# Four bias rows spread in another way, V columns loaded early, a new order of the steps, and the last root on ScalarE

## What was changed

1. `wm` is gone: the products of the identity with itself at the start and after `tx.1`.
2. b1 is loaded as two rows, split into hi and lo on ScalarE and VectorE (new step `bs`), and spread by two fp32r products a half, in place of one float32 product. b2 and a are no longer spread by TensorE: a DMA writes each to all 128 partitions. A step `br.2` remains, which halves b2 on ScalarE. The SP queue waits for the split of b1 before it loads adj.
3. The first piece of W1 is issued by the SP queue, no longer by ScalarE's.
4. The V columns of W_qkv are loaded by themselves, early and split as pieces 10 and 11; before, they were cut out of the whole rows of W_qkv, which are still loaded for q and k. There are 24 weight steps, before there were 26.
5. For the last tile ScalarE takes the square root, with its function's table called for ahead of it, and VectorE the reciprocal. The normalisation of tile 6 moves from VectorE to ScalarE.
6. Every step of `SCHEDULE` has a new place.

```diff
-h.0 wm.0 wm.1 S.0 br.0 hd.0 w.0 xb.0 rs1.0 br.1 tx.0 txe.0 txe.1 tx.1 wm.2 w.1 br.2 ya.0 yb.0 ya.1 ya.2 w.2 w.3 ya.3 h.1 relu.0 st1.0 yb.1
-yb.2 yb.3 relu.1 br.3 xb.1 tx.2 st1.1 txe.2 hd.1 wc.0 S.1 y1.2 w.4 w.5 gs.0 bv.0 txe.3 tx.3 t2.0 xb.2 bv.1 t2e.0 bv.2 w.6 y1.3 bv.3 w.7 t2.1
...
+h.0 bs.0 hd.0 S.0 w.0 br.0 txe.0 br.1 tx.0 w.1 txe.1 tx.1 w.2 w.3 h.1 ya.0 ya.1 yb.0 ya.2 relu.0 st1.0 relu.1 ya.3 gs.0 yb.1 st1.1 yb.2 yb.3
+S.1 tx.2 txe.2 hd.1 bv.0 wc.0 rs1.0 t2.0 w.4 txe.3 bv.1 gs.1 w.5 tx.3 bv.2 br.2 w.6 bv.3 w.7 t2e.0 y1.2 t2.1 rs1.1 t2e.1 y1.3 w.8 xb.0 bv.4
...
+V_COLUMNS = ap["L3_Wqkv"].rearrange("(k p) (h i d) -> i p k h d", p=P, i=3, d=DHEAD)[2]
+    for i, k in enumerate((slice(0, 2), slice(2, 4))):
+        pieces.append((V_COLUMNS[:, k], raw2[i], Vh[:, k, :], Vl[:, k, :], None))
...
         load_x(0)
+        load_weights(sp, 0)
         load_x(1)
...
+        sp.dma_start(b2_all, ap["L0_b2"].partition_broadcast(P)).then_inc(bias_in, 16)
+        sp.dma_start(wa_all[:, :], ap["L1_a"].partition_broadcast(P)).then_inc(bias_in, 16)
         wait_rests(sp, W1_PIECES)
         for i in range(W2_PIECES, FIRST + 2):
             load_weights(sp, i)
+        sp.wait_ge(b1_split, 2)
         sp.dma_start(An[:, :, :], ap["adj"][:, :, :]).then_inc(adj_in, 16)
...
-        for row, name, n in ((b1_all, "L0_b1", DH), (b2_all, "L0_b2", D), (wa_all, "L1_a", D)):
-            act.dma_start(row[0:1, 0:n], ap[name].rearrange("(o n) -> o n", o=1)).then_inc(rows_in, 16)
-        load_weights(act, 0)
+        act.dma_start(b1_rows, ap["L0_b1"].rearrange("(o n) -> o n", o=2)).then_inc(rows_in, 16)
...
+            if step == "bs":
+                act.wait_ge(rows_in, 16)
+                act.wait_ge(consts_ok, 3)
+                act.copy(row_of, ident[0:2, 0:2])
+                act.copy(b1_hi, b1_rows).then_inc(b1_split, 1)
...
+        act.wait_ge(consts_ok, 4)
+        act.activation(eps_of[:, 1:2], eps_of[:, 0:1], ACT.Sqrt)
+        act.wait_ge(rs5, 2 * TILES)
+        act.activation(Z[0], Z[0], ACT.Identity, bias=col(CH - 2, SHIFT), scale=col(CH - 2, RS)).then_inc(x4_ok, 1)
+        act.wait_ge(mv5, 2 * TILES)
+        act.activation(col(CH - 1, VE), col(CH - 1, MV + 1), ACT.Sqrt, bias=eps_of[:, 0:1]).then_inc(ve, 1)
...
+                dve.wait_ge(ve, 5 * TILES)
+                dve.reciprocal(col(c, RS), col(c, VE)).then_inc(rs5, 1)
...
-            if step == "br":
-                pe.wait_ge(rows_in, 3 * 16)
-                row = (b1_all[0:1, 0:D], b1_all[0:1, D:DH], b2_all[0:1, :], wa_all[0:1, :])[t]
-                pe.matmul(BR_HOME[t], ones[0:1, 0:1].to_broadcast([1, P]), row, start=True, stop=True).then_inc(rows_ps, 1)
+            if step == "br" and t < 2:
+                alone(b1_split, 2)
+                for i, row in enumerate((b1_hi, b1_lo)):
+                    mm = pe.matmul(BR_HOME[t], row_of[:, t:t + 1].to_broadcast([2, P]), row, start=i == 0, stop=i == 1)
+                mm.then_inc(rows_ps, 1)
...
-            if step == "wm":
-                for k in range(3 if t else 8):
-                    pe.matmul(psA[3][:, 0:P], ident[:, :], ident[:, :], start=True, stop=True)
```

More of the change, by code:

```diff
@@ L42 @@
 MASKED = 2.0 ** 100
-POOL_RESTS = range(8, 22)
+POOL_RESTS = range(8, 20)
 SCHEDULE = [(step, int(index)) for step, index in (entry.split(".") for entry in """
-h.0 wm.0 wm.1 S.0 br.0 hd.0 w.0 xb.0 rs1.0 br.1 tx.0 txe.0 txe.1 tx.1 wm.2 w.1 br.2 ya.0 yb.0 ya.1 ya.2 w.2 w.3 ya.3 h.1 relu.0 st1.0 yb.1
-yb.2 yb.3 relu.1 br.3 xb.1 tx.2 st1.1 txe.2 hd.1 wc.0 S.1 y1.2 w.4 w.5 gs.0 bv.0 txe.3 tx.3 t2.0 xb.2 bv.1 t2e.0 bv.2 w.6 y1.3 bv.3 w.7 t2.1
-gs.1 rs1.1 ra.0 t2e.1 y2.0 w.8 bv.4 rs1.2 rs1.3 relu.2 rs2.0 wa.0 relu.3 u.0 rs2.1 w.9 y2.1 t2.2 st1.2 gs.2 st1.3 z1.0 xb.3 rs2.2 p.0 gs.3
@@ L51 @@
[L51 to L62, removed]
@@ L63 @@
-x4.5 av.7 z4.6 wo.6 wo.7 z4.7 x4.6 x4.7 rs5.7
+h.0 bs.0 hd.0 S.0 w.0 br.0 txe.0 br.1 tx.0 w.1 txe.1 tx.1 w.2 w.3 h.1 ya.0 ya.1 yb.0 ya.2 relu.0 st1.0 relu.1 ya.3 gs.0 yb.1 st1.1 yb.2 yb.3
+S.1 tx.2 txe.2 hd.1 bv.0 wc.0 rs1.0 t2.0 w.4 txe.3 bv.1 gs.1 w.5 tx.3 bv.2 br.2 w.6 bv.3 w.7 t2e.0 y1.2 t2.1 rs1.1 t2e.1 y1.3 w.8 xb.0 bv.4
+rs1.2 relu.2 y2.0 ra.0 wa.0 y2.1 t2.2 xb.1 u.0 w.9 st1.2 relu.3 t2.3 sb.0 rs1.3 y2.2 sb.1 z1.0 st1.3 gs.2 gs.3 rs2.0 t3.0 y2.3 rs2.1 t3.1
+xb.2 p.0 rs2.2 u.1 sb.2 t2e.2 xb.3 f.0 z1.1 x1.0 p.1 t2e.3 xb.4 u.2 x1.1 f.1 y3.0 rs3.0 rs2.3 t3.2 tx.4 y3.1 z1.2 rs3.1 p.2 x1.2 t3e.0 t3e.1
@@ new lines @@
+f.2 z2.0 t3e.2 rs3.2 y1.4 tx.5 txe.4 u.3 z1.3 x2.0 z2.1 xb.5 sb.3 y3.2 p.3 w.10 x1.3 rs1.4 f.3 u.4 t3.3 w.11 y1.5 y3.3 z2.2 rs1.5 txe.5 tx.6
+t3e.3 x2.1 t2.4 relu.4 st1.4 rs3.3 gs.4 txe.6 relu.5 st1.5 x2.2 y1.6 t2.5 tx.7 z2.3 t2e.4 u.5 y2.4 x2.3 gs.5 txe.7 xb.6 relu.6 xb.7 st1.6
+z1.4 gs.6 t2e.5 rs1.6 rs2.4 y1.7 t2.6 p.4 rs1.7 relu.7 w.12 w.13 rs2.5 x1.4 st1.7 t2e.6 z1.5 gs.7 u.6 sb.4 y2.5 f.4 p.5 w.14 t2e.7 z1.6 w.15
+p.6 f.5 x1.5 rs2.6 t2.7 y2.6 sb.5 u.7 w.16 x1.6 y2.7 t3.4 sb.6 z1.7 t3e.4 f.6 t3.5 rs2.7 w.17 rs3.4 p.7 w.18 y3.4 z2.4 t3.6 rs3.5 t3e.5 x1.7
@@ new lines @@
+rs3.6 f.7 sb.7 m0.0 t3e.6 z2.5 t3e.7 y3.5 z2.6 t3.7 x2.4 y3.6 m0.1 x2.5 y3.7 rs3.7 w.19 z2.7 x2.6 rs4.0 g0.0 x2.7 m0.2 w.20 w.21 g0.1 g0.2
+m1.0 m0.3 w.22 m1.1 w.23 m1.2 rs4.1 g0.3 g1.0 g1.1 m2.0 b3.0 rs4.2 b3.1 m1.3 g1.2 za.0 g2.0 m2.1 b3.2 z3.0 g1.3 b3.3 x3.0 m2.2 z3.1 g2.1
+m2.3 x3.1 g2.2 xp.0 xp.1 z3.2 x3.2 bo.0 g2.3 z3.3 cm.0 x3.3 qk.0 xp.2 xp.3 s.0 sm.0 s.1 sm.1 qk.1 v.0 v.1 ta.0 s.2 ta.1 s.3 av.0 v.2 av.1
+bo.1 wo.0 z4.0 bo.2 sm.2 sm.3 rs4.3 wo.1 m0.4 z4.1 x4.0 v.3 ta.2 m0.5 bo.3 g0.4 ta.3 av.2 g0.5 av.3 m1.4 wo.2 x4.1 rs5.0 g1.4 m1.5 z4.2
@@ L64 @@
+rs5.1 z4.3 rs5.2 wo.3 m2.4 m0.6 m0.7 g1.5 g0.6 g0.7 m2.5 b3.4 g2.4 b3.5 z3.4 rs4.4 m1.6 rs4.5 rs4.6 m1.7 b3.6 cm.1 z3.5 x3.4 g2.5 x4.2 g1.6
+b3.7 x3.5 g1.7 m2.6 xp.4 xp.5 m2.7 g2.6 z3.6 rs5.3 bo.4 g2.7 x4.3 rs4.7 z3.7 bo.5 rs5.4 x3.6 qk.2 x3.7 xp.6 s.4 xp.7 s.5 rs5.5 sm.4 sm.5 v.4
+qk.3 ta.4 v.5 s.6 s.7 av.4 sm.6 v.6 ta.5 wo.4 z4.4 rs5.6 sm.7 v.7 bo.6 x4.4 av.5 ta.6 ta.7 z4.5 wo.5 av.6 x4.5 av.7 bo.7 wo.6 z4.6 wo.7 z4.7
+x4.6 rs5.7 x4.7
 """.split())]
@@ L99, in build @@
     QK = sb("QK", [P, 2 * KD, 2 * P])
-    ident, ones, mhalf, ln_ld = sb("ident", [P, P]), sb("ones", [P, 2]), sb("mhalf", [P, 1]), sb("ln_ld", [P, 1])
+    ident, ones, mhalf, eps_of, ln_ld = sb("ident", [P, P]), sb("ones", [P, 2]), sb("mhalf", [P, 1]), sb("eps_of", [P, 2]), sb("ln_ld", [P, 1])
     vectors = sb("vectors", [P, DH + 2 * D])
@@ L120, in build @@
     VE, RS, S, RI, CI, PZ = range(6)
-    QZ = 24
+    QZ, SHIFT = 24, 26
     MV, BN, NMX, NB, SUM, REC, RLA = 6, 8, 16, 24, 32, 40, 48
@@ L137, in build @@
     VEC_HOME = 0
+    b1_rows, b1_hi, b1_lo = F[0:2, :, :].rearrange("p c j -> p (c j)"), Th[0:2, CH - 1, D:DH], Tl[0:2, CH - 1, D:DH]
+    row_of = Tl[0:2, 2, 0:2]
     def by_graph(bank2, h):
         return bank2[:, h, 0:CH * HX].rearrange("p (c i) -> p c i", c=CH)
-    BR_HOME = (psB[0], psB[1], psA[3], psB[3])
+    BR_HOME = (psB[0], psB[1])
     def flat2(W, k):
@@ L165, in build @@
     W1_PIECES, W2_PIECES, FIRST = 4, 8, len(pieces)
+    V_COLUMNS = ap["L3_Wqkv"].rearrange("(k p) (h i d) -> i p k h d", p=P, i=3, d=DHEAD)[2]
+    for i, k in enumerate((slice(0, 2), slice(2, 4))):
+        pieces.append((V_COLUMNS[:, k], raw2[i], Vh[:, k, :], Vl[:, k, :], None))
+    LATE = len(pieces)
     for n, (name, (hi, lo)) in enumerate(zip(("L2_W1", "L2_W2", "L2_W3", "L3_Wout"), (G1hl, G2hl, G3hl, WO))):
@@ L169, in build @@
     PLAIN = len(pieces)
-    V_PIECES = PLAIN + KD
+    QK_PIECES = PLAIN + KD
     raw_qkv = [W.rearrange(pattern) for W, pattern in (
@@ L237, in heads @@
         return W.rearrange("p (h d) -> p h d", d=DHEAD)
-    consts_ok, ident0, S_zero, AA_zero, KB_zero, ones_ok = sems("consts_ok ident0 S_zero AA_zero KB_zero ones_ok")
+    consts_ok, ident0, S_zero, AA_zero = sems("consts_ok ident0 S_zero AA_zero")
     vec_in, cols_ps, cols_sb, bv_ok, v_ps, v_sb, wac_ok = sems("vec_in cols_ps cols_sb bv_ok v_ps v_sb wac_ok")
-    rows_in, rows_ps, rows_sb, masks_in, AT_in, adj_in, rsa_ok = sems("rows_in rows_ps rows_sb masks_in AT_in adj_in rsa_ok")
+    rows_in, rows_ps, rows_sb, masks_in, AT_in, adj_in, rsa_ok, bias_in, b1_split = sems("rows_in rows_ps rows_sb masks_in AT_in adj_in rsa_ok bias_in b1_split")
     load_in = [sem(f"load_in{i}") for i in range(FIRST)]
@@ L280, in load_weights @@
     def load_weights(queue, i):
+        if FIRST <= i < LATE:
+            for k in range(2):
+                queue.dma_start(pieces[i][1][:, k, :].rearrange("p (h d) -> p h d", d=DHEAD), pieces[i][0][:, k]).then_inc(loaded(i)[0], 16)
+            return
         queue.dma_start(pieces[i][1], pieces[i][0]).then_inc(loaded(i)[0], 16)
@@ L297, in loaded @@
             return load_in[i], 16
+        if i < LATE:
+            return load_in[i - FIRST], 3 * 16
         if i < PLAIN:
-            return load_in[i - FIRST], 2 * 16
-        return (load_in[i - PLAIN], 3 * 16) if i - PLAIN < KD - 1 else (load_in[W2_PIECES], 2 * 16)
```

(83 more changed lines are left out.)

## The program it belongs to

```python
# x: [128 graphs, 64 nodes, 512], adj: [128, 64, 64]; every layer: x = layernorm(x + gnn(x))
# layer 0, hypergraph convolution, twice (512 -> 1024 -> 512):
H = (adj != 0); w = adj[:, 0, :]
Dn = 1 / (H @ w); Be = 1 / H.sum(axis=1)
out = Dn * (H @ (Be * (H^T @ (x @ W^T)))) + b
h = layer_norm(relu(conv(x, W1, b1)), gamma, beta); y = conv(h, W2, b2) + x
# layer 1: y = x @ w; s = y @ a
A = s_i + s_j; A = tanh(A / 8) * 8; A = where(A >= 0, A, 0.1 * A); A = exp(A) * adj
A = A / A.sum(-1) * adj.sum(-1); out = A @ x @ w
# layer 2: three times adj @ (x @ W) + b, relu after the first two
# layer 3: attention, 8 heads of 64
q, k, v = x @ W_qkv; attn = softmax(q k^T / 8) * 0.33 + 0.33 * adj + 0.33 * exp(-adj)
out = (attn @ v) @ W_out + b_out
```

## Baseline

| | before |
| --- | --- |
| time, median of 2 runs (lowest to highest) | 390.11 us (390.01 to 390.21) |
| the profiled execution's own time | 389.72 us |
| its span on the slowest core, core 2 | 387.8 us |
| spans of cores 0 to 3, granted TensorE clock | 386.8 to 387.8 us, 0.915 |
| spans of cores 4 to 7, granted TensorE clock | 365.6 to 368.9 us, 0.991 to 0.997 |
| TensorE busy, share of the span | 378.0 us, 97% |
| VectorE, ScalarE, GpSimd busy | 253.8, 133.6, 93.5 us |
| share of TensorE in the chain that ended last | 96% |
| TensorE's listed waits on core 2, all together | 1.6 + 0.8 + 0.7 + 0.5 + 0.4 + 0.3 = 4.3 us |
| DMA in the first 30 us | 7.89 MB, mean 263 GB/s |

### One profiled run, no edit

The page is one execution under the profiler, slowest core; times in us unless marked ns, Lnnn a source line. Parts: engine busy times, 40 slices in busy tenths (PEclk is TensorE's granted clock), DMA queues, the critical chain, the costliest instruction groups (busy, mean ns, idle before and its releaser), DMA issues.

```text
span 387.8 us, 6149 instructions; the slowest of 8 cores (365.6 to 387.8 us)
## 1 busy us (share of the span) xinstructions
PE 378.0 (97%) x2351; PEld 328.0 (85%) x2351; DVE 253.8 (65%) x482; ACT 133.6 (34%) x330; POOL 93.5 (24%) x134
## 2 busy tenths in 40 slices
PE   8999999999999999999999999999999999999994
PEld 6878869888888889788878899988888888999884
DVE  3777999847496658588755575348646558160985
ACT  2635433211221225344342232626343222271620
POOL 1122023604041337598100062000131101000021
PEclk9888888888888888889999999999999999999998
DMA  6993400151000032423241110000100000000002
GB/s 180 320 288 81 152 0 0 23 169 72 11 1 29 27 108 72 174 74 117 75 114 29 27 44 2 3 2 0 56 14 2 27 0 29 1 3 2 2 30 81
DMA packets 12420, 23.63 MB, mean 61 GB/s; under 512 B 2259, under 2 KB 3171, under 8 KB 12390
## 3 DMA queue, kind: packets, MB, share of 16 engines
q1 hardware_dynamic: 11776, 22.29, 18.6%
q10 hardware_dynamic: 614, 0.93, 0.8%
HBM read 19.02 MB, written 4.19 MB: 60 GB/s over the span
## 4 chain that ended last, share of the span: by engine, by line
PE 96%; ACT 1%; DVE 1%; issue 1%; POOL 0%; POOLq 0%; DVEq 0%
PE ps L943 19%; PE ps L944 19%; PE ps L947 19%; PE ps L937 15%; PE ps L1091 4%; PE ps L1093 4%; PE ps L1092 4%; PE ps L1116 2%; PE ps L998 2%; PE ps L979 1%; PE ps L1007 1%; PE ps L1110 1%; PE ps L1011 1%; PE ps L1014 1%; PE ps L1102 1%
## 5 line engine op out<-in xcount | busy, mean ns | idle before, releaser
L631 DVE TENSOR_TENSOR Tl<-ps,Th 128x512 fp32r<-128x512 f32 x72 | 48.4, 684 | 30.3 <-ACT Th L599 9.5
L425 POOL TENSOR_SCALAR sm<-sm 128x1 f32<-128x1 f32 x40 | 14.3, 358 | 219.2 <-DVE sm L719 179.0
L943 PE MATMUL ps<-W2h,Th 128*128 128x512 f32 x96 | 41.6, 433 | 0.0
L944 PE MATMUL ps<-W2l,Th 128*128 128x512 f32 (+1 forms) x100 | 40.7, 410 | 0.0
L943 PE MATMUL ps<-W1h,Th 128*128 128x512 f32 x80 | 33.9, 424 | 0.0
L944 PE MATMUL ps<-W1l,Th 128*128 128x512 f32 x80 | 33.3, 416 | 0.0
L947 PE MATMUL ps<-W2h,Tl 128*128 128x512 f32 x96 | 26.8, 419 | 0.0
L427 POOL TENSOR_TENSOR sm<-sm,mhalf 128x1 f32<-128x1 f32 x40 | 25.4, 634 | 3.3
L581 ACT ACTIVATE R<-R 128x512 f32<-128x512 f32 x16 | 10.0, 631 | 41.3 <-DVE R L835 41.3
L944 PEld LDWEIGHTS ps<-W2l,Th 128*128 128x128 f32 x100 | 20.9, 209 | 3.5
L612 ACT ACTIVATE E<-E,sm 128x64 f32<-128x64 f32 x64 | 21.3, 336 | 6.4 <-DVE sm L872 6.4
(11 more groups left out here) (218 smaller groups left out, 952.5 us busy)
## 6 DMA issues: line engine op xcount, KB each, us to landing
X<-in_x SPq DMA_DIRECT2D x8, 256.0 KB, 7.5
E<-in_L_W SPq DMA_DIRECT2D x4, 512.0 KB, 8.1
x<-R SPq DMA_DIRECT2D x8, 256.0 KB, 2.1
X<-x SPq DMA_DIRECT2D x8, 256.0 KB, 3.3
out<-E SPq DMA_DIRECT2D x7, 256.0 KB, 2.0
E<-in_L_W1T SPq DMA_DIRECT2D x3, 512.0 KB, 10.9
E<-in_L_Wqkv SPq DMA_DIRECT2D x2, 768.0 KB, 5.2
AA<-in_L_W2T SPq DMA_DIRECT2D x2, 512.0 KB, 12.6
```

The lines of the kernel that those rows point to most:

```text
L425: pool.tensor_scalar(col(c, VE), col(c, MV + 1), eps, None, ALU.add).then_inc(ve, 1)
L631: return dve.tensor_tensor(lo, full, hi.bitcast(F32), ALU.subtract)
L943: pe.matmul(dst, hi[k], W[0][k], start=k == 0, stop=False)
L944: pe.matmul(dst, hi[k], W[1][k], start=False, stop=False)
```

## On the chip

New time over old: 0.9532, so faster.

| | before | after |
| --- | --- | --- |
| time, median (lowest to highest) | 390.33 us (389.37 to 419.01), 10 runs | 372.53 us (371.69 to 373.46), 11 runs |
| profiled execution's own time | 389.72 us | 372.72 us |
| span on the slowest core | 387.8 us | 370.9 us |

The ratio is 0.9532, 95% interval 0.9507 to 0.9557: faster, by far more than the 4 us that were forecast, and outside the range. The kernel before ran with a lowered TensorE clock on some cores in every execution of this comparison (by the cores' clocks in the profiled one, by times of 389.4 us and more in the others), the kernel after in none, so here the lowered executions are the result and not a disturbance beside it.

What follows compares the result with a forecast made beforehand. TensorE was taken to bound the kernel, busy 378.0 of 387.8 us. The sum was 390.1 - 2.3 - 1.3 - 0.5 - 0.5 + 0.5 = 386.0 us, range 382.0 to 388.8 us.

Steps and rivals of the forecast that it cites:

- start of 390.1 us: Whole kernel: the time before the change, from which the forecast savings were subtracted and to which its charge was added.
- the case that all held their clock: Slowest core, at 0.81 for over 150 us: all cores granted nearly 1, time near 367 us; over 2% faster 0.18.
- First weight product 2.3 us earlier: Start: without identity products behind tx.1 and b2's spread, first weight products begin near 12.0 instead of 14.34 us; 2.3 us.
- a mere filling of a wait: Start, ahead of S: the identity products only filled a wait for data, so no saving was counted for them.
- Spread of the row a gone, 1.3 us: Later in the first layer: pure TensorE work spreading a goes away, saving 1.3 us.
- Tail 0.5 us: End, last aggregate to normalisation: root and reciprocal with one hop less take about 0.7 instead of 1.2 us; 0.5 us.
- The new order wins back 0.5 us: TensorE's listed waits, 4.3 us in sum with 1.6 before its first product: the new order saves 0.5 us.
- Clock charge 0.5 us at the start: No products before 6.5 us: the half-speed stretch at 10 to 13 us may reach the first weight products; costs 0.5 us.
- The way to slower, about 6 us: First weight products at half clock and adj late behind short packets: 6 us more, near 392 us; over 2% slower 0.03.

Runs made afterwards that it cites:

- run 22: Not a run's label: "run" is a verb here; the identity products of the kernel before run 22 records in 4.95 us on core 2.

## Review

### Why the time fell by 17.8 us and the prediction missed it

**The main cause is TensorE's clock, and not the work that was taken out.** In the first comparison all ten executions of the kernel before took 389.4 us or more. In its profile cores 0 to 3 ran at 0.81 of the clock from 18.9 to 178.8 us and took 387 us, while cores 4 to 7 held it and took 366.6 us (medians). None of the changed kernel's twelve executions had such a core. When both kernels ran once more on one chip, where the kernel before lowered in only 4 of 29 executions, they took the same time at a held clock: 373.03 us after, 372.39 us before, ratio 1.0024, interval 0.9996 to 1.0051. There the difference of 17.8 us is gone, with both kernels unaltered. So the change's own steps together are worth nothing in the time, and the clock is worth all of it.

**Taking the lower clock as a constant of the kernel was the step that failed.** The prediction saw the four cores at 0.81, counted their lowered clock into its start of 390.1 us and left it there, gave 367 us for the case that all held their clock, and dismissed it with "nothing in the change asks for it", at a chance of 0.18 for faster by over 2%. The profile of the kernel before held the sign against that: four cores held nearly 1 in the very same program. A clock that one half of the chip has and the other has not is not set by the program alone. The later runs showed as much: the unaltered kernel before fell in 6 of 7 executions on one chip and in 1 of 17 on another. The case should have had a far larger chance. The 367 us given for the case of a held clock were too low by 5.5 us, since the forecast savings were not there.

**Whether the change kept the clock up, and by what, is not settled.** The identity products alone are not it: sixteen of the nineteen put back into the changed kernel, they brought no lowered pair in four executions on a chip where the kernel before had one in six of seven; left out of the kernel before, they still left one in two of four. Nor is the change a safeguard: on the chip of the equal times it lowered in four of twelve executions, the kernel before beside it in four of 29. Since it is not known whether both kernels of the first comparison ran on the same chip, the chip stands as a rival to every step of the change. Argued, not shown: the changed order has more pauses of TensorE (a wait of 3.0 us at 44 us, one of 1.7 us at 61 us), and a lighter load in the first 20 us. But in the one traced fall, on the kernel before, the clock went at 18.9 us, earlier than any of these pauses comes, so they can't keep off a fall like that one; and with sixteen identity products put back at the start the clock stayed up all the same.

The terms of the sum, measured at full clock:

- **First weight product 2.3 us earlier.** It moved from 14.0 to 12.5 us (medians of the eight cores), 1.5 us. The identity products ahead of the averaging matrices had been called a mere filling of a wait, and that mis-sized the term. Without them the mixing of x over the graphs starts 0.4 us later (at 9.05 instead of 8.68 us) and its sixteen records take 3.78 instead of 3.33 us (medians), though eight take 1.16 us later in the kernel. With these products put back into the changed kernel, on another run and perhaps another chip, the first weight product starts at 10.35 us, and the cores are 1.0 us shorter (368.7 against 369.7 us).
- **Spread of the row a gone, 1.3 us.** The products are gone. The 1.33 us was read from a core at 0.81; on the cores at full clock they had taken 1.12 us, so this was slightly too large.
- **Tail 0.5 us.** Right: 1.16 us became 0.61 us from the end of the aggregate to the normalisation.
- **The new order wins back 0.5 us.** Wrong in sign. TensorE's waits behind its first product grew from 3.6 us (median of cores 4 to 7 before) to 8.9 us (median of the eight cores after). The largest single one, 3.0 us, is before the beta row's spread, now ahead of the second layer and waiting for VectorE. The kernel before with only its early steps in the new order took 377.7 us against 372.4 us.
- **Clock charge 0.5 us at the start.** Right in size: from the first weight product to the thirteenth it took 3.3 us after and 2.9 us before (medians). The mixing was slow in both kernels; seven of eight cores of the kernel before showed a clock of 0.50 in it, between 9 and 14 us.
- **The way to slower, about 6 us.** It did not come about. By its own figures it was priced too low: 9 us of work at full clock takes 9 us more at half clock.

Together, from the 366.6 us of the median core that held its clock before: minus 1.5, 1.1 and 0.5, plus 5.3 for the waits and 0.4 for the slower first weight products, gives 369.2 us; the median core after is 369.9 us, and 0.7 us stay open. Core for core at a held clock it is a loss of 2.8 us (medians 367.0 and 369.8 us on the same chip). In the time of the slowest core only 0.6 us of it is seen (median time 373.03 against 372.39 us), because the kernel before varies more from core to core (its slowest core's median is 370.6 us, 3.6 us above its median core; after it is 371.2 us, 1.4 us above).

The fallen executions cost different amounts. On the kernel before a lowered pair with a mean clock of 0.91 to 0.92 is 20 us longer (387.5 against 367.0 us), on the changed kernel 13 us (383 against 369.8 us), at nearly the same mean clock, about 0.915 and 0.919. No lowered execution of the changed kernel was traced, so where in it the fall comes was not seen; that it lies over steps less bound by TensorE is a guess.

### What to carry to other kernels

Look at the clock of each core before adding up what a change removes: where some cores of one program show 0.81 for 150 us and others 1, the lowered ones set the time by 20 us, more than the 4 us of the steps that were added up. Take the work's worth from the cores that held it, repeat both kernels on several chips, and give the clock's tipping either way a chance of its own, in the forecast and in what is concluded. And a speed that comes from the clock is not the schedule's merit: here the new order lengthened TensorE's waits from 3.6 to 8.9 us, and only the clock hid it.

### What was not expected of the hardware

- **The clock falls by pairs of cores, and it depends on the chip.** Lowered were always both cores of a pair (0 and 1, 2 and 3, 4 and 5, 6 and 7), and any number of pairs from one to three in one execution. On the three chips that the experiments came to, the kernel before lowered in 6 of 7, in 1 of 17 and in 6 of 45 executions; in the first comparison it did in all ten (by their times of 389 us and more). The Trainium skill, "TensorE: Matmul & The Clock Gate", section "Part 1: The HAM clock gate", describes a peak-current limit that takes a whole die of four cores to 13/16 of the clock once three of them run dense matmuls. The level agrees with the 0.81 here. That the whole die falls does not: in one execution of the changed kernel cores 2 and 3 were at 0.918 and 0.919, and cores 0 and 1 of the same die at 0.999 and 0.998.
- **It ends while the load goes on.** In the traced fall it lasted from 18.9 to 178.8 us, and TensorE was busy for all of the 2 us in which it ended. There is a longer form: executions of 407 to 422 us, with a pair's mean clock down to 0.81, which leaves no room for a stretch at full clock. On the chip with 45 executions of the kernel before, five of its six lowered ones were of this form, and none of the changed kernel's four there.
- **The granted clock in the profile is no guide to the first microseconds.** It reads 1.00 for the changed kernel from the start, while its mixing products take 0.236 us a record up to 13 us and 0.145 us later (3.78 us for 16, 1.16 us for 8). The identity products of the kernel before run 22 records in 4.95 us on core 2, 0.225 us each, and on core 6 eight of them, those just ahead of the first useful product, in 1.12 us, 0.140 us each. Durations of equal products tell the speed there; the clock's row, at 1.00 for all of these, does not.
